# Graph kernel: the bf16 adjacency of the convolution is turned by VectorE instead of TensorE, and the exactness check moves to ScalarE

**Profile.** One profiled execution on the slowest core, in us unless ns is written; L12 is line 12 of the kernel. 1 busy time (PEld: TensorE's weight loads), 2 busy tenths in 40 slices (PEclk: granted clock), 3 DMA queues, 4 the chain that ended last, 5 costly groups with the idle time before them and its releaser, 6 DMA issues.

```text
span 2171.8 us, 39253 instructions
## 1 busy us (share of the span) xinstructions
PE 2098.9 (97%) x12160; PEld 1772.9 (82%) x12160; DVE 1262.3 (58%) x2683; ACT 1057.8 (49%) x2163; POOL 734.0 (34%) x556
## 2 busy tenths in 40 slices
PE   3999999999999999989999999999999997999999
PEld 2788888888888888868888888888888886777777
DVE  5666666666666666656666666666666665222122
ACT  3644444444444444555444444454544546544443
POOL 6044444444444444402444444444444442000000
PEclk9999999999999999999999999999999998999999
DMA  6844444444444444355444444444444445233332
GB/s 203 242 123 135 126 132 129 126 140 139 131 139 132 143 132 139 121 150 173 132 143 133 139 131 135 126 137 128 129 132 126 134 134 167 67 129 128 125 117 92
DMA packets 176278, 295.38 MB, mean 136 GB/s; under 512 B 13936, under 2 KB 101232, under 8 KB 176240
## 3 DMA queue, kind: packets, MB, share of 16 engines
q1 hardware_dynamic: 151280, 269.79, 40.4%
q10 hardware_dynamic: 24096, 22.03, 3.0%
q0 software_dynamic: 864, 3.15, 0.4%
HBM read 219.41 MB, written 75.50 MB: 136 GB/s over the span
## 4 chain that ended last, share of the span: by engine, by line
PE 93%; DVE 2%; DMA 2%; issue 1%; ACT 1%; SPq 1%; ACTq 0%; DVEq 0%
PE bank L1003 21%; PE bank L225 12%; PE bank L223 12%; PE bank L224 12%; PE bank L1176 11%; PE bank L1007 11%; PE bank L986 10%; PE bank L1163 3%; DMA hch<-h_dram 2%; SPq L292 1%; DVE stats L748 0%; PE bank L1020 0%; PE bank L1131 0%; PE bank L1038 0%; DMA x_all<-in_x_dram 0%
## 5 line engine op out<-in xcount | busy, mean ns | idle before, releaser
L452 POOL TENSOR_TENSOR S<-S,adj_ring 128x512 f32<-128x512 f32 x512 | 696.8, 1361 | 1055.2 <-ACT S L543 1055.2
L1003 PE MATMUL bank<-wh,pt 128*128 128x512 f32 x2048 | 744.2, 395 | 0.0
L488 ACT CAST pt<-bank 128x512 fp32r<-128x512 f32 x512 | 300.2, 586 | 818.0 <-PE bank L986 817.7
L1007 PE MATMUL bank<-wh,pt 128*128 128x256 f32 x2048 | 599.8, 298 | 3.7 <-DVE pt L763 3.5
L813 DVE TENSOR_SCALAR_CACHE_REDUCE S<-bank 128x512 f32<-128x512 f32 x512 | 351.6, 688 | 388.4 <-PE bank L225 386.1
L763 DVE TENSOR_TENSOR pt<-bank,pt 128x512 fp32r<-128x512 f32 x512 | 352.7, 689 | 148.5 <-ACT pt L488 148.5
L1003 PEld LDWEIGHTS bank<-wh,pt 128*128 128x128 f32 x2048 | 385.5, 188 | 63.7
L225 PE MATMUL bank<-ws_hi,wht 128*128 128x512 f32 x1024 | 399.9, 390 | 0.0
L224 PE MATMUL bank<-ws_lo,wht 128*128 128x512 f32 x1024 | 398.4, 389 | 0.0
L223 PE MATMUL bank<-ws_hi,wht 128*128 128x512 f32 x1024 | 398.1, 389 | 0.0
L1007 PEld LDWEIGHTS bank<-wh,pt 128*128 128x128 f32 x2048 | 386.9, 189 | 7.8 <-DVE pt L763 5.3
(11 more groups left out here) (93 smaller groups left out, 1381.2 us busy)
## 6 DMA issues: line engine op xcount, KB each, us to landing
adj_ring<-in_adj_dram SPq DMA_DIRECT2D x256, 512.0 KB, 4.1
adj_bf_dram<-adj_bf SPq DMA_DIRECT2D x128, 256.0 KB, 3.5
adj_bf_tile<-adj_bf_dram SPq DMA_DIRECT2D x32, 1024.0 KB, 5.3
wht<-wht_dram SPq DMA_DIRECT2D x64, 256.0 KB, 3.3
hch<-h_dram SPq DMA_DIRECT2D x16, 512.0 KB, 4.5
wht_dram<-wt_hi SPq DMA_DIRECT2D x32, 256.0 KB, 2.7
wht_dram<-wt_lo SPq DMA_DIRECT2D x32, 256.0 KB, 3.6
h_res<-h_dram SPq DMA_DIRECT2D x64, 128.0 KB, 3.2
```

The costliest lines, as they stand in the source:

```text
L452: pool.tensor_tensor(s, s, adj_ring[:, q, part * CW:(part + 1) * CW], ALU.mult).then_inc(masked, 1)
L488: act.copy(pt_hi[:, par, :], TURN_BANKS[par][:, :]).then_inc(pt_hi_ready, 1)
L1003: ins = pe.matmul(ACC_BANKS[par][:, :], pt_hi[:, b, col], wh[:, k, :, :].rearrange("p a d -> p (a d)"), start=k == 0, stop=k == TILES - 1)
L1007: ins = pe.matmul(ACC_BANKS[par][:, 0:D], pt_lo[:, b, col], wh_hi[:, k, :], start=False, stop=False)
```

**Old kernel.**

- time, median of 3 runs: 2175.57 us (2174.72 to 2175.7)
- profiled execution, its span: 2171.8 us
- TensorE matmuls busy: 2098.9 us (97%)
- VectorE busy: 1262.3 us (58%)
- ScalarE busy: 1057.8 us (49%)
- GpSimd busy: 734.0 us (34%)
- HBM traffic: 295.38 MB, mean 136 GB/s
- load of one bf16 tile (1024 KB, 32 times): 5.3 us from issue to landing
- granted TensorE clock: full in nearly every slice

**Computes.**

```python
def _gat_layer(x, W, adj):                 # twice
    proj = x @ W
    Wh, Ws = jnp.split(proj, 2, axis=-1)
    scores = Wh @ Ws.T
    a = jax.nn.softmax(scores, axis=-1) * adj
    out = a @ Wh
    out = out + x
    return jax.nn.leaky_relu(out, NEG_SLOPE)

def _L1_gnn_ref(x, adj_matrix, weight):    # once, after the layers
    deg = jnp.sum(adj_matrix, axis=1)
    dinv = (deg + 1.0) ** (-0.5)
    aug = dinv[:, None] * (adj_matrix + jnp.eye(n, dtype=adj_matrix.dtype)) * dinv[None, :]
    return jax.nn.relu(aug @ x @ weight)

h = jnp.maximum(_layernorm(x, axis=-1), 0.0)
x = x + _L0_gnn_ref(h, adj, L0_gnn_W_stack)
h = jnp.maximum(_layernorm(x, axis=-1), 0.0)
x = x + _L1_gnn_ref(h, adj, L1_gnn_weight)
```

**Patch.** The bf16 copy is stored with its columns regrouped: of every 128 columns, block c of 32 goes to quarter c of the row, so a store writes runs of 256 elements. A tile is loaded in four DMAs, one to each group of 32 partitions, with the 32-row blocks side by side. One VectorE instruction then transposes the 32x32 blocks of a piece and so gives the whole turned piece in SBUF. TensorE's turns and the bf16 identity are gone. The compare on VectorE is replaced by a ScalarE pass that reads the low 16-bit halves of the float32 piece as uint16 and sums them; it writes into the buffer that the bf16 copy then overwrites.

```diff
-        adj_bf_dram = nc.dram_tensor("adj_bf_dram", (PIECES, N, AW), bf16).ap()
+        adj_bf_dram = nc.dram_tensor("adj_bf_dram", (N, QUADS, N // QUADS), bf16).ap()
...
-                sp.dma_start(adj_bf_tile[:, par, :, :], adj_bf_dram[:, ds(t * P, P), :].rearrange("q p n -> p q n")
-                             ).then_inc(adj_bf_landed[par], 16)
+                for c in range(QUADS):
+                    sp.dma_start(adj_bf_tile[c * 32:(c + 1) * 32, par, :, :],
+                                 adj_bf_dram[ds(t * P, P), c, :].rearrange("(a i) x -> i a x", i=32)
+                                 ).then_inc(adj_bf_landed[par], 16)
...
+                    sp.dma_start(adj_bf_dram[ds(row_tile(l, t2 * 2, 0) * P, P), :, q * QW:(q + 1) * QW],
+                                 adj_bf[:, q % 2, :].rearrange("p (c x) -> p c x", c=QUADS)
                                  ).then_inc(bf_stored[q % 2], 16)
...
+                    act.activation(adj_bf[:, q % 2, :], adj_ring[:, q, :].bitcast(mybir.dt.uint16)[:, 0:2 * AW:2],
+                                   ACT.Copy, accum_out=inexact[:, ds(tile * PIECES + q, 1)]
+                                   ).then_inc(low_checked, CPP + last * CHUNKS)
+                    act.wait_ge(low_checked, pieces_done(t2, q))
+                    act.activation(adj_bf[:, q % 2, :].rearrange("p (c m j) -> p c m j", c=QUADS, j=32),
+                                   adj_ring[:, q, :].rearrange("p (m c j) -> p c m j", c=QUADS, j=32), ACT.Copy,
+                                   accum_out=deg_part[:, ds(tile, 1), q:q + 1]
+                                   ).then_inc(deg_counted, CPP + last * CHUNKS)
...
             def copy_bf(t, q):
                 act.wait_ge(bf_turned, t * PIECES + q + 1)
-
+                if not (first(t) and q < 2):
+
+                    act.wait_ge(accumulated, CONV * CHUNKS + (t * PIECES + q - 1) * CPP)
                 act.copy(pt[:, q % 2].rearrange("p a n -> p (a n)"),
-                         TURN_BF[q % 2]).then_inc(bf_copied, 1)
+                         adj_bf_turned[:, q % 2, :]).then_inc(bf_copied, 1)
...
-                def compare(t2, q):
-
-                    dve.wait_ge(deg_counted, (l * (TILES // 2) + t2) * CHUNKS + (q + 1) * CPP)
-                    dve.wait_ge(masked, (l * TILES + t2 * 2) * CHUNKS + (q + 1) * CPP)
-                    piece = adj_ring[:, q, :]
-                    dve.scalar_tensor_tensor(piece, piece, 1.0, adj_bf[:, q % 2, :], ALU.mult, ALU.not_equal,
-                                             accum_out=inexact[:, ds(row_tile(l, t2 * 2, 0) * PIECES + q, 1)]
-                                             ).then_inc(compared, CPP)
...
+            def turn_bf(t, par, t2, q):
+                if q == 0:
+                    dve.wait_ge(adj_bf_landed[par], (t2 + 1) * (16 * QUADS))
+                if not (first(t) and q < 2):
+                    dve.wait_ge(bf_copied, t * PIECES + q - 1)
+                dve.transpose(adj_bf_turned[:, q % 2, :].rearrange("p (m a i) -> p m a i", a=QUADS, i=32),
+                              adj_bf_tile[:, par, :, q * QW:(q + 1) * QW].rearrange("p a (m j) -> p m a j", j=32)
+                              ).then_inc(bf_turned, 1)
+
             def exact_step(t, par, t2, more, before):
-                if before:
-                    finish_out(t - 1, 1 - par, t2 if par else t2 - 1)
+                for q in range(PIECES):
+                    turn_bf(t, par, t2, q)
+                    if q == 2 and before:
+                        finish_out(t - 1, 1 - par, t2 if par else t2 - 1)
...
-            def turn_bf(par, q):
-
-                for j in range(AW // P):
-                    ins = pe.transpose(TURN_BF[q % 2][:, j * P:(j + 1) * P],
-                                       adj_bf_tile[:, par, q, j * P:(j + 1) * P], ident_bf[:])
-                ins.then_inc(bf_turned, 1)
...
             def exact_step(t, par, t2, more):
                 for q in range(PIECES):
-                    if q < PIECES - 1:
-                        turn_bf(par, q + 1)
-                    elif more:
-                        pe.wait_ge(adj_bf_landed[1 - par], (t2 + par + 1) * 16)
-                        turn_bf(1 - par, 0)
                     multiply_bf(t, par, q)
```

More of the change, by code:

```diff
@@ L41, in gnn_kernel @@
     GROUPS = 4
+    QUADS = 4
+    QW = AW // QUADS
     TPG = TILES // GROUPS
@@ L49, in gnn_kernel @@
     COUNT_AT = (5, 7)
-    COMPARE_AT = (1, 2, 4, 6)
     last_step_c = CHUNKS - LEAD
@@ L87, in gnn_kernel @@
         ident = sb("ident", [P, P], f32)
-        ident_bf = sb("ident_bf", [P, P], bf16)
         inexact = sb("inexact", [P, TILES * PIECES], f32)
@@ L141, in gnn_kernel @@
         x1 = sb("x1", [P, TILES, D], f32, conv_scope)
-        adj_bf_tile = sb("adj_bf_tile", [P, 2, PIECES, AW], bf16, conv_scope)
+        adj_bf_tile = sb("adj_bf_tile", [P, 2, QUADS, N // QUADS], bf16, conv_scope)
+        adj_bf_turned = sb("adj_bf_turned", [P, 2, AW], bf16, conv_scope)
         v_raw = sb("v_raw", [P, DH, D], f32, conv_scope)
@@ L156, in gnn_kernel @@
         SCORE_BANKS, TURN_BANKS, ACC_BANKS = bank[0:4], bank[4:6], bank[6:8]
-        TURN_BF = [b[:, :].bitcast(bf16) for b in TURN_BANKS]
         HT_BANKS, WH_BANKS, WS_BANKS, NAT_BANKS = bank[0:2], bank[2:4], bank[4:6], bank[6:8]
         G_BANKS = bank[2:4], bank[4:6]
-        ident_zeroed, ident_ready, ident_bf_ready = sem("ident_zeroed"), sem("ident_ready"), sem("ident_bf_ready")
+        ident_zeroed, ident_ready = sem("ident_zeroed"), sem("ident_ready")
         x_landed = [sem(f"x_landed{g}") for g in range(GROUPS)]
@@ L166, in gnn_kernel @@
         stats_ready = sem("stats_ready")
-        compared, bf_stored = sem("compared"), [sem(f"bf_stored{p}") for p in range(2)]
+        low_checked, bf_stored = sem("low_checked"), [sem(f"bf_stored{p}") for p in range(2)]
         inexact_row_ready, inexact_most_ready = sem("inexact_row_ready"), sem("inexact_most_ready")
@@ L278, in load_hres, with store_bf @@
                     sp.dma_start(x_in[:, par, :], x[ds(tile * P, P), :]).then_inc(hres_landed[par], 16)
-                def store_bf(t2, q):
-                    sp.wait_ge(deg_counted, (l * (TILES // 2) + t2) * CHUNKS + (q + 1) * CPP)
-                    sp.dma_start(adj_bf_dram[q, ds(row_tile(l, t2 * 2, 0) * P, P), :], adj_bf[:, q % 2, :]
+                def store_bf(t2, q, wait=True):
+                    if wait:
+                        sp.wait_ge(deg_counted, (l * TILES + t2 * 2) * CHUNKS + (q + 1) * CPP)
+                    sp.dma_start(adj_bf_dram[ds(row_tile(l, t2 * 2, 0) * P, P), :, q * QW:(q + 1) * QW],
+                                 adj_bf[:, q % 2, :].rearrange("p (c x) -> p c x", c=QUADS)
                                  ).then_inc(bf_stored[q % 2], 16)
@@ L325, in _ @@
                 sp.wait_ge(scores_made, l * (TILES * CHUNKS) + 1)
+                sp.wait_ge(deg_counted, (l * TILES) * CHUNKS + 2 * CPP)
                 load_hres(0, 0)
                 for q in range(2):
-                    store_bf(0, q)
+                    store_bf(0, q, wait=False)
                 def ahead(t, par, t2, more):
@@ L337, in ahead @@
                         if par == 0:
-                            sp.wait_ge(compared, (l * (TILES // 2) + t2) * CHUNKS + (q + 1) * CPP)
-                        else:
-                            sp.wait_ge(masked, g * CHUNKS + (q + 1) * CPP)
+                            sp.wait_ge(deg_counted, g * CHUNKS + (q + 1) * CPP)
+                        sp.wait_ge(masked, g * CHUNKS + (q + 1) * CPP)
                         load_adj(t + 1, 1 - par, q)
@@ L417, in _ @@
                                pattern=[[-1, P]], channel_multiplier=1).then_inc(ident_ready, 1)
-            pool.wait_ge(ident_ready, 1)
-            pool.tensor_copy(ident_bf[:], ident[:]).then_inc(ident_bf_ready, 1)
             for n, (g0, g1) in enumerate(SPANS):
@@ L544, in exp_chunk, with pieces_done @@
                                    accum_out=exp_sum[:, par, c:c + 1]).then_inc(exp_done, 1)
+                def pieces_done(t2, q):
+                    return (l * TILES + t2 * 2) * CHUNKS + (q + 1) * CPP
                 def count_degree(t2, q):
@@ L551, in count_degree @@
                         k = l * (TILES // 2) + t2
-                        act.wait_ge(compared, k * CHUNKS + (q - 1) * CPP)
                         act.wait_ge(bf_stored[q % 2], k * (16 * PIECES // 2) + (q // 2) * 16)
-                    act.activation(adj_bf[:, q % 2, :], adj_ring[:, q, :], ACT.Copy,
-                                   accum_out=deg_part[:, ds(row_tile(l, t2 * 2, 0), 1), q:q + 1]
-                                   ).then_inc(deg_counted, CPP)
+                    tile = row_tile(l, t2 * 2, 0)
+                    last = q == PIECES - 1
+                    act.activation(adj_bf[:, q % 2, :], adj_ring[:, q, :].bitcast(mybir.dt.uint16)[:, 0:2 * AW:2],
[6 more added lines that the diff above has]
```

(11 more changed lines are left out.)

**Effect.** Change in run time: -2.8%.

| | before | after |
|---|---|---|
| time, median | 2175.14 us (4 runs, 2174.26 to 2175.7) | 2114.61 us (4 runs, 2113.77 to 2115.66) |
| ratio to before | | 0.9724, 95% interval 0.971 to 0.9738 |
| span of the profiled execution | 2171.8 us | 2112.6 us |

The kernel is 60.5 us faster. The prediction said 2098 us (2088 to 2125), so the direction and the range held, but 77 us were expected.

The account below looks back on a forecast made before the run. TensorE bounds the last stage; without turns its 6.8 us a tile nearly balances VectorE's 7.0, gaining 75 to 85 us, less a little at the start, with zero for the attention layers: 2098 us, range 2088 to 2125.

Parts of the forecast that it names:

- TensorE's pace without the turns: Last stage: eight weight loads 0.213 us apart leave 1.70 us a piece, 6.8 us a tile instead of 9.5, 85 us over 128 pieces.
- VectorE's share: Last stage: four turns of an estimated 1.2 us and the finish make 7.0 us a tile, just above TensorE's 6.8.
- The feared half rate of the transpose: Last stage: strided VectorE turn takes 2.4 us, 11.8 us a tile, adding 75 us, time 2250 us; chance of slower 0.09.
- The loads: Last stage: a tile's load took 5.3 us; as four issues it may take 6 to 7, just fitting behind two buffers.
- if it takes 8, some 20 us go back: Last stage: should a tile's load in four issues take 8 us, some 20 us of the gain are lost.
- The start of the stage: Start of the last stage: "a little" is taken off the gain of 75 to 85 us, with no separate size.
- The attention layers: Zero effect: ScalarE's second pass delays one cast about half a microsecond, with over a microsecond of slack; VectorE's compares hardly held TensorE.

**Why the prediction was right in its direction and 17 us too low.**

The main cause of the gain is that TensorE, which set the pace of the last stage, no longer turns the adjacency. From the first to the last cast the stage took 300.7 us before and takes 238.0 us now, 62.7 us less. The whole kernel went from 2175.14 to 2114.61 us, 60.5 us less. The prediction expected 77 us, from 75 to 85 us in the stage less a little at its start. Its mechanism held; two of its sizes were off, TensorE's own time for a tile and the time of the loads. That the error stayed at 17 us is in part luck: the prediction counted 7.0 us a tile for VectorE, which stood above its 6.8 for TensorE and so hid nearly half of what was wrong with that.

1. **TensorE's pace without the turns: predicted 6.8 us a tile, measured 7.25.** This is the term that was mis-sized first. The prediction took the distance of eight weight loads, 0.213 us, as the mean over a burst that began after a pause. The first distance after a pause is 0.11 us, the other ones are 0.23 us, and the mean of the seven hides both. The matmuls of such a burst had told more: the second starts 0.32 us after the first, the others 0.23 us apart. Once nothing interrupts the matmuls each costs 0.227 us. With all waits taken away (no loads but the first two tiles, a finish of two operations instead of four) the weight loads ran 28 in a row in 6.31 us, 0.227 us apart, and the kernel took 2107.37 us, 7.2 us less than after the change. So the most that this stage could have given is about 70 us (9.47 - 7.25 = 2.2 us a tile, 32 tiles), not 85. The Trainium skill, in "TensorE: Matmul & The Clock Gate", section "Back-to-back issue gap", gives about 216 ns as the isolated distance of matmuls with 512 columns and about 131 ns sustained with weight loads. That section doesn't say for which element type. The trace agrees with neither: it has 227 ns sustained for float32r at the full granted clock, 5% above the isolated figure and far from the sustained one, and the measurement decides.

2. **VectorE's share: predicted 7.0 us a tile, and that was right.** A turn of 1024 columns took 1.23 us where 1.2 was estimated from the adds. With the loads left out a tile took 7.28 us, of which VectorE waited 0.28 us, which leaves 7.0. The feared half rate of the transpose, 2.4 us a turn and a kernel of 2250 us, did not come. The Trainium skill says in the "Vector Engine (DVE) Microarchitecture Reference", section "The reshape front-end and per-opcode configuration", that the 32x32 transpose sustains one element per cycle per lane; the trace agrees as far as it goes: less the 0.16 us that the adds have beside their elements, a turn is 1.05 ns for each of its 1024 columns, and an element of the adds 1.04 ns.

3. **The loads: predicted 6 to 7 us behind two buffers, measured 8.0.** A tile comes in four loads into one of two buffers. From the end of the turn that frees a buffer to the first turn that uses it again 7.9 to 8.15 us pass. The first of the four loads is issued after 0.19 us, the last 1.5 us later (four issues 0.5 us apart), and the last one lands about 6 us after that. They land 1.2 us apart, so it is the transfers and not the issues that take the time. Turning a tile with the finish in between takes 7.0 us more, so a buffer comes round in 15.0 us, and two buffers give 7.5 us a tile. The prediction named this case ("if it takes 8, some 20 us go back") and gave it too little weight. How the late load reaches TensorE it didn't say: VectorE works in a fixed order, three turns of a tile, the finish of the tile before, the fourth turn. A load that is 1 us late delays all of them, and TensorE waits, above all for the fourth piece: in every two tiles it loses 0.5 us (15.0 less 2 x 7.25). The proof is a run with 256 columns in each matmul instead of 512: TensorE then waited 56.9 us between 1880 and 2100 us, each tile began as soon as its loads were there, and a tile still took 7.5 us (2112.91 us, one run). When the loads of all but the first two tiles were left out a tile fell to 7.28 us and the kernel to 2108.67 us. When two of the four finishing operations were left out instead, the kernel took 2108.51 us: VectorE still waited 21.4 us for loads in 29 tiles, but with a shorter finish its fourth piece was ready in time. Either cure brings the tile to TensorE's 7.25 us and no further. So the late loads cost 6 to 7 us (2114.61 less 2108.67 or 2107.37), and TensorE's true pace hides the rest of what they would have cost.

4. **The start of the stage: predicted "a little", measured 1.0 us.** The first piece now goes through a VectorE turn and a cast, one after the other. The first cast is 3.5 us later than before, and 2.5 us of that stood already at the end of the attention layers in this pair of traces. From the last product of the layers to the first cast it is 0.5 to 1.2 us more than before in the five traces that have the new stage.

5. **The attention layers: predicted zero, 1.0 us in the traces, nothing in the timed runs.** ScalarE had the room that was counted on: in the steady state a second pass over each piece shifts no tile by more than 0.01 us. The prediction had only looked at the steady state. In a layer's last tile there are no scores to make, so a chunk is shorter, the counting holds the casts, and TensorE waits longer for what is made of them: the last tile of each of the two layers is 0.5 us longer in all six traces that have the new check. At the start of a layer four passes instead of two stand before the first exponential, but whether that costs anything isn't shown: the shifts there differ by up to 2 us between traces of the same code. With the check alone changed in the kernel before, the last product of the layers moved from 1814.5 to 1816.5 us in one trace, and the timed runs took 2175.24 against 2175.11 us, ratio 0.9999 (0.9989 to 1.0009), so that more than about 2 us either way is excluded. In the same runs the compares, 221.6 us of VectorE's work, went away and no time with them.

The sum: 7.50 us a tile instead of 7.0 is 0.5 x 32 = 16 us, half of it TensorE's own pace (7.25) and half the late loads. The layers and the start of the stage took 3.5 us in the traces where "a little" was some 2 us (77 us expected, of 79 by the tile), which is 1.5 us more. Together they make the 17 us between 2098 and 2115. Why the transfers are slower than the single load of before stays open: from 1900 to 2100 us a packet of about the same size kept a DMA engine busy for 0.135 us instead of 0.096. Not tried were a single issue, a third buffer, a finer reload by pieces, or the finish behind the fourth turn.

**What to carry to other kernels.**

When an interleaved operation is taken from an engine, the pace of what stays has to be read from the middle of a long unbroken run, and from the matmuls, not from the weight loads of a burst behind a pause: 0.213 and 0.227 us a matmul are 14 us over 1024 of them. When a stage gets shorter, its double-buffered loads must fit in the new period: add up the way of one buffer (last use, issues, landing, next use) and divide by the number of buffers. When work is moved to an engine with room in the steady state, look at the first and last tile too, where it can be on the path. Before a shift of 1 or 2 us between two traces is given a cause, hold other traces of the same code against it: here it came to 0.5 to 2.5 us in six traces with the same change in the layers, of which 1.0 us repeated.

**What the runs showed of the hardware.**

- Float32r matmuls of 128x128 on 512 columns, each with its own weight load, start 0.227 us apart without interruption at the full granted clock (1.00, the level of 2.4 GHz); after a pause the second weight load follows the first after 0.11 us, but the second matmul follows the first only after 0.32 to 0.34 us.
- With 256 columns in each matmul TensorE waited for 56.9 of the 220 us from 1880 to 2100, and the granted clock was 0.85 on average from 1900 to 2100 us, where it was 1.00 with 512 columns. It is a mixture of the two levels: at 1.00 (1951.9 to 1952.6 us) the matmuls start 0.12 us apart, at 0.51 (1948.6 to 1951.7 us, the level of 1.2 GHz) 0.21 us. A tile took 7.5 us all the same.
- Four DMA issues in a row from one queue stand 0.5 us apart, and their four loads of 256 KB, each into 32 partitions, landed 1.2 us apart: from the first issue to the last landing 7.6 us, where the one load of 1024 KB into 128 partitions of before had a median of 5.3 us.
- A VectorE instruction that transposes the 32x32 blocks of 128x1024 bf16 elements, with runs of 32 elements on both sides, took 1.23 us, no more for an element than an add (1.05 against 1.04 ns).
